# A loop of four turns written out, and unread products in five waits of TensorE

## The chip, the core and the metric

The kernel runs on one core of a Trainium2 chip. The metric is the device time of one execution in microseconds. Five engines work side by side and meet at semaphores: TensorE (PE, its weight loads shown as PEld), VectorE (DVE), ScalarE (ACT), GpSimd (POOL) and SyncE (SP), which issues the DMAs here. TensorE's clock has two levels in the records, 2.4 and 1.2 GHz; the profile shows the granted share of the full level as PEclk.

## The reference

Eight sequences of 512 rows and 128 columns pass through eight layers, each added to its input behind a layer norm:

```
x = x + attention_a(norm(x))          # 16 heads, causal softmax
x = x + experts(norm(x))              # 8 experts, the best 2 weighted, silu(g) * u
x = x + attention_b(norm(x))
x = x + experts(norm(x))
x = x + linear_attention(norm(x))     # keys and queries divided by their lengths, kq * decay, beta * v
x = x + adapters(norm(x))             # gate on the mean row, the best 2 of 8, gelu bottleneck
x = x + relative_attention(norm(x))   # q.k plus a skewed product with relative embeddings, causal
x = x + adapters(norm(x))
```

All is float32. No sequence reads another, so each takes the same path.

## The kernel before

Weights are loaded and brought into place once, in the first 40 us. Then the sequences are worked in pairs, a and b: a turn is one pair through all eight layers, and there are four turns. All intermediate values stay on the chip. Each engine has its own program for a turn, and in it the order of its work is written out by hand; semaphores that count up within a turn hold the engines together.

The turn is the body of a loop on each engine (`Fori`, lines 474, 645, 924, 1640 and 2156). At its end each engine adds one to `ended` and waits for `started`; SP waits for four of them, clears all semaphores of the turn, adds one to `started`, and goes on with the DMAs of the pair: the store of b, a wait for the stores, the load of the next b. The next a is loaded, and its first norm made, inside the old turn already, over the last adapters of b, so that a turn begins with projections of a (`project`, L1055), which ACT moves to SBUF (L728, L730) and which the first score rows read (L1076); DVE takes their row maxima (L1764).

`fill` (L946) makes products that nobody reads: a 128 x 128 identity against 512 columns in bf16, into a bank that is free at that place. The kernel before has them in the projections and the first pairs of the relative heads, and six behind the end of a turn.

The places that the change touches on TensorE:

- `pe_lin`, linear attention, once for a and once for b. Behind the scores of the first two heads (L1357) come two value products (L1337), and then `states(0)` (L1370), which waits for all key rows and for the values that DVE has scaled (L1922). The scores of the next column wait for DVE's masked scores (L1932). ACT makes the first exponent of a call, for beta, at L779.
- `pe_rel`, relative heads, once for a and once for b. ACT takes the first part of the queries at L690. Heads go in pairs; for each pair three groups of q.k products are made (`qk`, L1544), whose banks DVE empties into the scores with a sum (L2075); transposes for the row maxima (L1555) and of the probabilities (L1570) stand between.
- `pe_adapters`, the second call of it: the transpose of the gate's weights (`mix_column`, L1444), which ACT copies (L850), and then the bias products (`up_bias`, L1460), which wait for that copy.

Of the kernel before, what the change touches and what calls it, by code (L numbers as in the profile page):

```python
# [38 lines left out]
NC2 = H * DM // P  # L39
# [74 lines left out]
def build(nc, a_x, a_wq, a_wk, a_wv, a_wo, b_wattn, b_wout, m_ws, m_bs, m_wg, m_wu, m_wd,  # L114
# [9 lines left out]
    with ExitStack() as ctx:  # L124
# [163 lines left out]
        set_up = sem("vector_set_up")  # L288
        weights = sem("weights_ready")
        started = sem("turn_started")  # L290
        x_in = [sem(f"x_{n}_loaded") for n in "ab"]
        x_out = sem("x_stored")

# [151 lines left out]
        @block.sync  # L445
        def _(sp):
            with nc.allow_non_contiguous_dma(reason="biases by partition"):
                for dst, src in loads:
                    sp.dma_start(dst, src).then_inc(loaded, 16)
            for m in range(2):  # L450
                sp.dma_start(xs[m][:, :, :], x_rows[m]).then_inc(x_in[m], 16)
            for dst, src in expert_loads:
                sp.dma_start(dst, src).then_inc(experts_in, 16)
            for dst, src in lin_loads:
                sp.dma_start(dst, src).then_inc(lin_in, 16)

            sp.wait_ge(ended, 4)
            sp.sem_clear(turn_sems)
            sp.nop().then_inc(started, 1)

            def turn(b, last):
                sp.wait_ge(x_done, 2 * CALLS - 2)
                sp.dma_start(xs[0][:, :, :], x_rows[0 if last else 2 * b + 2]).then_inc(x_in[0], 16)
                sp.dma_start(out_rows[2 * b], a_out).then_inc(x_out, 16)
                sp.wait_ge(x_done, 2 * CALLS)
                sp.wait_ge(ended, 4)
                sp.sem_clear(turn_sems)
                sp.nop().then_inc(started, 1)
                sp.dma_start(out_rows[2 * b + 1], xs[1][:, :, :]).then_inc(x_out, 16)
                sp.wait_ge(x_out, 32 * b + 32)  # L470
                if not last:
                    sp.dma_start(xs[1][:, :, :], x_rows[2 * b + 3]).then_inc(x_in[1], 16)

            with sp.Fori(0, B // 2 - 1) as b:
                turn(b, False)
            turn(B // 2 - 1, True)


        def attn_call(n):
# [112 lines left out]
        def _(eng):  # L592
# [49 lines left out]
            pool_norm(eng, 0)  # L642
            eng.nop().then_inc(ended, 1)
            eng.wait_ge(started, 1)
            with eng.Fori(0, B // 2) as b:
                eng.memset(max_tile[:, :, :, :], 0.0).then_inc(s_zero, 1)
                pool_attn(eng, 0)
                for n in range(2):
                    pool_norm(eng, moe_call(n) + 1)
                pool_attn(eng, 1)  # L650
                for n in range(2, 4):
                    pool_norm(eng, moe_call(n) + 1)
                for n in range(2):
                    pool_norm(eng, lin_call(n) + 1)
                    pool_lin(eng, n)
                for n in range(2):
                    pool_norm(eng, adapter_call(n) + 1)
                for n in range(2):
                    pool_rel(eng, n)
                    pool_norm(eng, rel_call(n) + 1)  # L660
                for n in range(2, 4):
                    pool_norm(eng, adapter_call(n) + 1)
                eng.nop().then_inc(ended, 1)
                eng.wait_ge(started, b + 2)

        def spread_job(w, at):

# [249 lines left out]
        @block.scalar  # L917
        def _(eng):
            eng.wait_ge(weights, 6)
            act_norm(eng, 0, 6)  # L920
            eng.wait_ge(xnT_ok, 1)
            eng.nop().then_inc(ended, 1)
            eng.wait_ge(started, 1)
            with eng.Fori(0, B // 2) as b:
                act_attn(eng, 0, float(HD) ** -0.5)
                for n in range(2):
                    act_moe(eng, n)
                act_attn(eng, 1, float(P) ** -0.5)
                for n in range(2, 4):
                    act_moe(eng, n)  # L930
                for n in range(2):
                    act_lin(eng, n)
                act_adapters(eng, 0)
                for n in range(2):
                    act_rel(eng, n)
                act_adapters(eng, 2)
                eng.wait_ge(xnT_ok, CALLS)
                eng.nop().then_inc(ended, 1)
                eng.wait_ge(started, b + 2)


        def fill(eng, bk, count):
# [341 lines left out]
        def pe_lin(eng, n):  # L1284
# [129 lines left out]
            for c in range(NC2 + 3):  # L1414
                if c < NC2:
                    scores(c)
                    if c < 2:
                        value_products(NT + 2 * c)
                        value_products(NT + 2 * c + 1)
                    states(c)  # L1420
                if 1 <= c <= NC2:
                    outputs(c - 1)
                if c >= 3:
                    transposes(c - 3)
                if c >= 4:
                    out_rows(c - 4)
# [13 lines left out]
        def pe_adapters(eng, n):  # L1440

            def mix_column(m):
                eng.wait_ge(d_ws, m + 1)
                eng.transpose(bank(6)[0:E, 0:P], gates[m // 2]["w"][:, m % 2, :], ident[:, :]).then_inc(d_wTp, 1)  # L1444

            def down(m):

                for k in range(KD):
                    if k == KD - 1:
                        mix_column(m)  # L1450
                    adapter_down(eng, m, k)

            def out(m, t):
                return bank(4 + m % 2)[:, P * t:P * t + P]

            def up_bias(m):
                eng.wait_ge(d_wTs, m + 1)
                eng.wait_ge(x_done, 2 * adapter_call(n))
                for t in range(NT):
                    eng.matmul(out(m, t), gates[m // 2]["wT"][0:E, m % 2, :], up_b[:, :], start=(t == 0), stop=False,  # L1460
                               skip_group_check=True)

            def up(m, tiles):
                if tiles[0] == 0:
                    eng.wait_ge(d_hs, KD * (m + 1))
                    eng.wait_ge(d_ups, m + 1)
                for t in tiles:
                    for k in range(KD):
                        i = eng.matmul(out(m, t), d_hids[:, m % 2, k, P * t:P * t + P],
                                       gates[m // 2]["up"][:, m % 2, k, :], start=False, stop=(k == KD - 1),  # L1470
                                       skip_group_check=True)
                if t == NT - 1:
                    i.then_inc(d_y, 1)

            if n == 0:
                down(n)
            else:
                mix_column(n)
            up_bias(n)
            if n == 0:  # L1480
                pe_norm(eng, adapter_call(n + 1), 7)
                up(n, (0, 1))
            else:
                up(n, (0,))
                pe_norm(eng, adapter_call(n + 1), 7)
                up(n, (1,))
            eng.wait_ge(xnT_ok, adapter_call(n + 1))
            gate_products(eng, n + 1, 7)
            up(n, (2, 3))
            down(n + 1)  # L1490
            up_bias(n + 1)
            up(n + 1, (0, 1))
            if n == 0:
                pe_norm(eng, adapter_call(n + 1) + 1, 0)
            up(n + 1, (2, 3))
            if n > 0:
                pe_norm(eng, adapter_call(n + 1) + 1, 0)

        def pe_rel(eng, n, w):
# [89 lines left out]
            for i in range(PAIRS + 2):  # L1589
# [19 lines left out]
                    qk(i, 2)  # L1609
                if i >= 4 and i % 2 == 0:  # L1610
                    weigh(i // 2 - 2)
                if i >= 2:
                    columns(2 * i - 3)
            weigh(NG - 1)
# [13 lines left out]
        def _(eng):  # L1628
# [8 lines left out]
            pe_norm(eng, 0, 6)  # L1637
            eng.nop().then_inc(ended, 1)
            eng.wait_ge(started, 1)
            with eng.Fori(0, B // 2) as b:  # L1640
                pe_attn(eng, 0, w_a)
                for n in range(2):
                    pe_moe(eng, n)
                pe_attn(eng, 1, w_b)
                for n in range(2, 4):
                    pe_moe(eng, n)
                for n in range(2):
                    pe_lin(eng, n)
                pe_adapters(eng, 0)
                for n in range(2):  # L1650
                    pe_rel(eng, n, w_r)
                pe_adapters(eng, 2)
                eng.nop().then_inc(ended, 1)
                fill(eng, 3, 6)
                eng.wait_ge(started, b + 2)


        @block.vector
        def _(eng):
# [493 lines left out]
            norm_rows(0)  # L2153
            eng.nop().then_inc(ended, 1)
            eng.wait_ge(started, 1)
            with eng.Fori(0, B // 2) as b:
                steps[0] = 0
                attn(0, 16 * b + 16)
                for n in range(2):
# [9 lines left out]
                adapters(2, 16 * b + 32)  # L2169
                eng.nop().then_inc(ended, 1)  # L2170
                eng.wait_ge(started, b + 2)


# [25 lines left out]
```

## Time and profile before

| | |
|---|---|
| median of 3 runs | 3770.71 us (3769.31 to 3771.27) |
| profiled execution | 3765.51 us |
| its span, first to last instruction | 3763.6 us |
| PE busy | 3535.8 us, 94% |
| DVE, ACT, POOL busy | 61%, 46%, 22% |
| mean granted clock of PE | 0.991 |

Busy times are unions over an engine's instructions; a PE product's end is modelled and holds a tail after its last column. The chain of waits follows the last instruction back through what released each step.

### The profile page before, as it was taken

How to read it: one execution, taken by the hardware profiler on the slowest of the kernel's cores; microseconds unless marked ns; L12 is line 12 of the kernel's file. 1: busy time of each engine (PE TensorE's matmuls, PEld its weight loads, DVE VectorE, ACT ScalarE, POOL GpSimd, SP SyncE). 2: the span in 40 equal slices, each digit the busy share in tenths (PEclk: the TensorE clock that was granted, in tenths of full speed). 3: DMA queues.
4: the chain of work that ended last, by engine and by line, in shares of the span. 5: the costliest groups of instructions: out<-in, count | busy, mean ns of one | idle time of the engine just before them, and what ended most of it. 6: DMA issues, size and time to landing. Idle time of an engine off the chain costs nothing.

```text
span 3763.6 us, 78185 instructions
## 1 busy us (share of the span) xinstructions
PE 3535.8 (94%) x30803; PEld 2396.7 (64%) x30879; DVE 2281.3 (61%) x7482; ACT 1730.3 (46%) x3542; POOL 823.1 (22%) x1374
## 2 busy tenths in 40 slices
PE   6999999988999999998899999999889999999988
PEld 3666667766566666776556566776655656677666
DVE  4546455677554645667755555557676555456776
ACT  3425333476442523356644252335664335234656
POOL 3202023411120302332021030233302102033330
PEclk9999999999999999999999999999999999999999
DMA  3000000000000000000000000000000000000000
GB/s 90 2 1 2 1 1 1 2 2 2 13 1 1 2 1 1 1 2 2 1 13 1 1 2 1 1 1 2 2 1 13 1 1 1 1 1 1 2 2 9
DMA packets 27032, 17.47 MB, mean 5 GB/s; under 512 B 9425, under 2 KB 26274, under 8 KB 26658
## 3 DMA queue, kind: packets, MB, share of 16 engines
q1 hardware_dynamic: 26658, 12.32, 1.2%
q8 instruction: 254, 4.16, 0.5%
q14 instruction: 120, 0.98, 0.1%
HBM read 10.22 MB, written 2.10 MB: 3 GB/s over the span
## 4 chain that ended last, share of the span: by engine, by line
PE 72%; DVE 10%; POOL 7%; ACT 6%; issue 4%; SPq 1%; DVEq 0%; another core or an unknown queue 0%; POOLq 0%
PE banks L1264 9%; PE banks L1231 8%; PE banks L1226 8%; PE banks L1076 5%; PE banks L1115 5%; POOL work L564 5%; PE banks L1130 4%; PE banks L1055 3%; PE banks L1318 3%; PE banks L1570 3%; ACT work L894 2%; ACT work L888 2%; PE banks L1385 2%; PE banks L1583 2%; DVE work L2075 2%
## 5 line engine op out<-in xcount | busy, mean ns | idle before, releaser
L1764 DVE CUSTOM_DVE_ANT_0 work<-banks,mask_row 128x512 f32<-128x512 f32 (+3 forms) x1024 | 433.9, 487 | 277.4 <-PE banks L1076 277.4
L721 ACT ACTIVATE work<-banks 128x512 f32<-128x512 f32 x352 | 209.3, 597 | 654.1 <-PE banks L1226 638.9
L1855 DVE TENSOR_TENSOR work<-work,banks 128x512 f32<-128x512 f32 x352 | 242.0, 688 | 426.4 <-PE banks L1231 404.6
L521 POOL TENSOR_TENSOR rstd<-rstd,half 128x4 f32<-128x4 f32 x65 | 65.6, 1009 | 1915.9 <-DVE rstd L1686 1915.9
L744 ACT ACTIVATE work<-banks 128x384 f32<-128x384 f32 (+1 forms) x768 | 358.8, 534 | 250.5 <-PE banks L1115 250.0
L1115 PE MATMUL banks<-work 32*128 32x512 f32 (+3 forms) x2048 | 443.7, 464 | 6.5 <-DVE work L1764 3.9
L1264 PEld LDWEIGHTS banks<-wd,work 128*128 128x128 f32 (+2 forms) x4096 | 355.0, 189 | 135.3 <-issue 131.4
L1076 PE MATMUL banks<-work 32*128 32x384 f32 (+3 forms) x2048 | 406.1, 457 | 11.9 <-ACT work L730 6.4
L1264 PE MATMUL banks<-wd,work 128*128 128x128 f32 (+2 forms) x4096 | 365.8, 278 | 0.0
L532 POOL TENSOR_SCALAR_AFFINE_SELECT work<-work 128x128 f32<-128x128 f32 (+1 forms) x768 | 253.4, 333 | 457.8 <-ACT work L744 434.5
L1076 PEld LDWEIGHTS banks<-work 32*128 32x128 f32 x2048 | 218.1, 184 | 116.2 <-issue 78.2
L1115 PEld LDWEIGHTS banks<-work 32*128 32x128 f32 x2048 | 243.0, 183 | 76.7 <-ACT work L744 39.4
L888 ACT ACTIVATE work<-work 128x512 f32<-128x512 f32 (+3 forms) x512 | 244.6, 553 | 86.4 <-DVE work L2091 86.4
L2075 DVE TENSOR_TENSOR work<-work,banks 128x512 f32<-128x512 f32 (+1 forms) x384 | 211.8, 593 | 73.4 <-PE banks L1544 51.0
L1570 PE MATMUL banks<-ident,work 128*128 128x128 f32 x1280 | 198.4, 287 | 44.9 <-ACT work L894 44.9
L2085 DVE CUSTOM_DVE_ANT_0 work<-banks,mask_row 128x512 f32<-128x512 f32 (+3 forms) x512 | 224.2, 486 | 21.8 <-PE banks L1555 21.8
L894 ACT ACTIVATE work<-banks 128x512 f32<-128x512 f32 (+1 forms) x384 | 187.8, 524 | 84.1 <-PE banks L1570 79.4
L1521 PEld LDWEIGHTS banks<-work,relT 128*128 128x128 bf16 x6144 | 187.4, 98 | 24.4 <-DVE work L2061 12.1
L1570 PEld LDWEIGHTS banks<-ident,work 128*128 128x128 f32 x1280 | 139.8, 143 | 94.7 <-ACT work L894 75.2
L1521 PE MATMUL banks<-work,relT 128*128 128x64 bf16 x6144 | 190.8, 193 | 7.8 <-POOL work L541 5.4
L564 POOL TENSOR_SCALAR_AFFINE_SELECT work<-work 128x256 f32<-128x256 f32 x256 | 179.8, 741 | 24.7 <-DVE work L2061 24.7
L1231 PE MATMUL banks<-xnT_a,wu 128*128 128x512 f32 x352 | 181.4, 597 | 2.0 <-DVE work L1855 2.0
(321 smaller groups left out, 6541.4 us busy)
## 6 DMA issues: line engine op xcount, KB each, us to landing
x_a<-in_L_attn_a_x_dram SPq DMA_DIRECT2D x5, 256.0 KB, 3.0
x_b<-in_L_attn_a_x_dram SPq DMA_DIRECT2D x4, 256.0 KB, 3.4
wg<-in_L_ffn_Wg_dram SPq DMA_DIRECT2D x2, 512.0 KB
wu<-in_L_ffn_Wu_dram SPq DMA_DIRECT2D x2, 512.0 KB
wd<-in_L_ffn_Wd_dram SPq DMA_DIRECT2D x16, 64.0 KB
out_dram<-work SPq DMA_DIRECT2D x4, 256.0 KB, 3.1
out_dram<-x_b SPq DMA_DIRECT2D x4, 256.0 KB, 3.7
wk_l<-in_L_attn_a_Wk_dram SPq DMA_DIRECT2D x1, 512.0 KB, 3.6
```

Source lines behind the costliest of these rows:

```text
L564: eng.affine_select(out=v, in_=v, compare_op=ALU.is_gt, fill=0.0, base=IC * c, pattern=[[0, H], [1, IC]], channel_multiplier=-1).then_inc( ...
L744: eng.activation(prob4[:, g % 2, hh, C_AT[j]:C_AT[j] + C_N[j]], bank(column_bank(c))[:, 0:C_N[j]], ACT.Exp).then_inc(s_exp, 1)
L888: eng.activation(v, v, ACT.Exp, bias=r_neg_max[:, h % RING, t:t + 1]).then_inc(r_p, 1)
L1076: m = eng.matmul(bank(row_bank(("row", k)))[:, col:col + N], q4[own, g % NG, P * t:P * t + P], k4[own, g % NG, 0:N], start=True, stop=True)
L1115: m = eng.matmul(bank(column_bank(c))[:, col:col + N], k4[own, g % NG, P * s:P * s + P], q4[own, g % NG, P * s:T], start=True, stop=True)
L1226: eng.matmul(bank(i % 2), wg[:, i, :], xnTs[n % 2][:, :], start=True, stop=True).then_inc(m_g, 1)
L1231: eng.matmul(bank(2 + i % 2), wu[:, i, :], xnTs[n % 2][:, :], start=True, stop=True).then_inc(m_u, 1)
L1264: m = eng.matmul(bank(expert_bank(e))[:, P * t:P * t + P], hidden[row:row + rows, i % HSLOTS, P * t:P * t + P], wd[row:row + rows, i, :], ...
L1521: m = eng.matmul(bank(k % 4)[:, 64 * (q % 8):64 * (q % 8) + 64], relT[:, rp, first:first + P], q_masked[c % 2][:, qp, q % IC, :], start=(g ...
L1570: m = eng.transpose(bank(5 + k % 2)[:, P * (b - first):P * (b - first) + P], r_prob[:, h % RING, ROW_AT[t] + P * s:ROW_AT[t] + P * s + P], ...
L1764: m = eng.tensor_tensor_reduce(out=summed[:, k % 2, col:col + N], in0=bank(bk)[:, col:col + N], in1=mask_row[:, T - N:T], scale=1.0, scala ...
L2075: eng.tensor_tensor(v, v, bank(r)[:, 0:JOB_N[j]], ALU.add).then_inc(r_sum, 1)
```

## The change

The loop over turns is written out on all five engines: four copies of the turn stand behind one another, with constants where a register counted. Behind the wait for `started` each of the four compute engines has a new empty instruction that adds one to a new semaphore, `entered`, which nobody waits for. Unread products are added at five places, and at the end of a turn there are four instead of six.

```diff
+        entered = sem("turn_entered")
...
-            with sp.Fori(0, B // 2 - 1) as b:
-                turn(b, False)
-            turn(B // 2 - 1, True)
+            for b in range(B // 2):
+                turn(b, b == B // 2 - 1)
...
-            with eng.Fori(0, B // 2) as b:          # POOL, ACT, PE and DVE alike
+            for b in range(B // 2):
...
                 eng.wait_ge(started, b + 2)
+                eng.nop().then_inc(entered, 1)
...
                         value_products(NT + 2 * c + 1)     # pe_lin
+                    if c == 0:
+                        eng.wait_ge(l_kr, NC2 * n + NC2)
+                        fill(eng, 2, 5)
                     states(c)
+                    if c == 0:
+                        fill(eng, 3, 3)
...
                 mix_column(n)                              # pe_adapters, second call
+                fill(eng, 7, 4)
             up_bias(n)
...
                     weigh(i // 2 - 2)                      # pe_rel, pairs
+                if i < 2:
+                    fill(eng, 7, (3, 6)[i])
                 if i >= 2:
                     columns(2 * i - 3)
...
                 eng.nop().then_inc(ended, 1)               # PE, end of a turn
-                fill(eng, 3, 6)
+                fill(eng, 3, 4)
                 eng.wait_ge(started, b + 2)
```

## Rows read from the trace of the kernel before

**Rows 1.** The page: DMA queues; the chain that ended last, by engine.

```profile
q8 instruction: 254, 4.16, 0.5%
...
PE 72%; DVE 10%; POOL 7%; ACT 6%; issue 4%; SPq 1%; DVEq 0%; another core or an unknown queue 0%; POOLq 0%
```

**Rows 2.** Windows at low clock, first, two, last, sum: busy (count), PEclk, DMA, GB/s.

```profile
631.24:634.65 3.41, 3.41 (x15) 1.96 (x12) 3.21 (x8) 0.28 (x1) 1.17 (x2) 0.50 0.00 0
...
972.57:979.40 6.83, 6.05 (x30) 1.10 (x22) 1.92 (x6) 1.73 (x3) 0.00 (x0) 0.50 0.13 37
...
1904.41:1907.82 3.41, 3.02 (x16) 0.68 (x16) 0.00 (x0) 1.23 (x2) 0.00 (x0) 0.50 0.29 82
...
3744.20:3751.02 6.82, 6.77 (x30) 6.41 (x30) 4.39 (x20) 3.56 (x5) 0.00 (x0) 0.50 0.00 0
sum 64.81, PE 62.57 PEld 44.09 DVE 44.49 ACT 22.12 POOL 8.60; mean PE 4.47 PEld 3.15 DVE 3.18 ACT 1.58 POOL 0.61
```

**Rows 3.** Line L1640, PE's loop: its jump, ns minimum/median/maximum.

```profile
L1640 PEldq COMPARE_BRANCH  x4: 83/3702/3987, 967.3 to 3761.0; - x4
```

**Rows 4.** Time line, start of turn 4: start us, us, engine line, [idle before <-releaser].

```profile
2831.09 0.95 POOL L646 MEMSET work<- 128x1024 f32 x1 [2.94 <-SPq L467]
...
2834.52 1.07 PE L1055 MATMUL banks<-xnT_a,spaced_q_a 128*32 128x512 f32 x8 [3.54 <-issue]
...
2838.51 0.69 DVE L1764 CUSTOM_DVE_ANT_0 work<-banks,mask_row 128x512 f32<-128x512 f32 x1 [8.62 <-PE banks L1076]
```

**Rows 5.** Time line, starts of turns 2 and 3.

```profile
971.29 1.06 PE L1055 MATMUL banks<-xnT_a,spaced_q_a 128*32 128x512 f32 x8 [3.84 <-issue]
...
976.72 0.69 DVE L1764 CUSTOM_DVE_ANT_0 work<-banks,mask_row 128x512 f32<-128x512 f32 x1 [10.35 <-PE banks L1076]
...
1904.80 1.94 PE L1055 MATMUL banks<-xnT_a,spaced_q_a 128*32 128x512 f32 x8 [3.92 <-issue]
...
1910.27 0.69 DVE L1764 CUSTOM_DVE_ANT_0 work<-banks,mask_row 128x512 f32<-128x512 f32 x1 [10.34 <-PE banks L1076]
```

**Rows 6.** Time line, start of turn 1.

```profile
41.03 0.95 POOL L646 MEMSET work<- 128x1024 f32 x1 [10.47 <-SPq L458]
41.06 1.93 PE L1055 MATMUL banks<-xnT_a,spaced_q_a 128*32 128x512 f32 x8 [8.82 <-SPq L458]
...
46.57 0.69 DVE L1764 CUSTOM_DVE_ANT_0 work<-banks,mask_row 128x512 f32<-128x512 f32 x1 [14.86 <-PE banks L1076]
```

**Rows 7.** Time line of ACT, turns 1 and 2: first instruction of four calls each.

```profile
511.59 0.22 ACT L779 ACTIVATE work<-banks 128x64 f32<-128x64 f32 x1 [2.44 <-PE banks L1291]
...
595.52 0.22 ACT L779 ACTIVATE work<-banks 128x64 f32<-128x64 f32 x1 [0.75 <-PE banks L1291]
...
699.72 0.60 ACT L690 ACTIVATE work<-banks 128x512 bf16<-128x512 f32 x1 [2.05 <-PE banks L960]
...
819.55 0.60 ACT L690 ACTIVATE work<-banks 128x512 bf16<-128x512 f32 x1 [0.43 <-PE banks L960]
...
1443.13 0.23 ACT L779 ACTIVATE work<-banks 128x64 f32<-128x64 f32 x1 [2.44 <-PE banks L1291]
...
1529.11 0.23 ACT L779 ACTIVATE work<-banks 128x64 f32<-128x64 f32 x1 [0.75 <-PE banks L1291]
...
1632.72 0.60 ACT L690 ACTIVATE work<-banks 128x512 bf16<-128x512 f32 x1 [2.05 <-PE banks L960]
...
1751.58 0.60 ACT L690 ACTIVATE work<-banks 128x512 bf16<-128x512 f32 x1 [0.43 <-PE banks L960]
```

**Rows 8.** Time line of PE, turn 1: the five waits, and products of `fill`.

```profile
544.75 0.94 PE L1370 MATMUL banks<-work 128*128 128x128 f32 x6 [1.49 <-DVE work L1922]
...
546.55 1.16 PE L1357 MATMUL banks<-work 64*128 64x128 f32 x16 [0.86 <-DVE work L1932]
...
743.11 1.47 PE L946 MATMUL banks<-relT,identb 128*128 128x512 bf16 x6
744.56 0.28 PE L1544 MATMUL banks<-work 48*128 48x256 bf16 x2
745.69 0.39 PE L1544 MATMUL banks<-work 48*128 48x512 bf16 x2 [0.85 <-DVE work L2075]
...
752.25 0.39 PE L1544 MATMUL banks<-work 48*128 48x512 bf16 x2 [1.46 <-DVE work L2075]
...
946.78 0.27 PE L1444 MATMUL banks<-ident,work 128*8 128x128 f32 x1
947.88 1.37 PE L1460 MATMUL banks<-up_b,work 8*128 8x128 f32 x8 [0.83 <-ACT work L850]
```

More of the change, by code:

```diff
@@ L923, in _ @@
             eng.wait_ge(started, 1)
-            with eng.Fori(0, B // 2) as b:
+            for b in range(B // 2):
                 act_attn(eng, 0, float(HD) ** -0.5)
@@ L939, in _ @@
                 eng.wait_ge(started, b + 2)
+                eng.nop().then_inc(entered, 1)
         def fill(eng, bk, count):
@@ L1639, in _ @@
             eng.wait_ge(started, 1)
-            with eng.Fori(0, B // 2) as b:
+            for b in range(B // 2):
                 pe_attn(eng, 0, w_a)
@@ L1653, in _ @@
                 eng.nop().then_inc(ended, 1)
-                fill(eng, 3, 6)
+                fill(eng, 3, 4)
                 eng.wait_ge(started, b + 2)
+                eng.nop().then_inc(entered, 1)
         @block.vector
@@ L2155, in _ @@
             eng.wait_ge(started, 1)
-            with eng.Fori(0, B // 2) as b:
+            for b in range(B // 2):
                 steps[0] = 0
@@ L2171, in _ @@
                 eng.wait_ge(started, b + 2)
+                eng.nop().then_inc(entered, 1)
 _INS = ['L0_attn_a_x', 'L0_attn_a_Wq', 'L0_attn_a_Wk', 'L0_attn_a_Wv', 'L0_attn_a_Wo', 'L0_attn_b_W_attn',
```

## The prediction

> **What bounds the kernel now.** I read the chain of waits first: matrix products (PE) make 72% of it, and nothing else comes near [rows 1]. So the question for each edit is only what it does to PE's time line. Then the windows with their granted clock. The clock is at its full level, 2.4 GHz, except in fourteen short stretches, 64.81 us together, where it is at half, 1.2 GHz; PE is busy for 62.57 us of them [rows 2]. By position, four of the fourteen lie in linear attention behind the first states, four in the first pairs of the relative heads, four in the last adapters, and two just behind the jump back to the start of a turn. Before each of them PE had idled or had done little. In linear attention and in the relative heads only one call of two is hit, so the same work stands in the trace at both levels, and the difference is the price. The third view is the time line around the end of a turn, the fourth the time line at the five places where products are added.
>
> All sums are made on the profiled execution, 3765.51 us with a span of 3763.6. The median of the runs is 3770.71, 5.2 us more; I come back to that.
>
> **Part 1, the loop written out.** Removed: the jump of each engine from the end of a turn to its start, three times. PE's own jump instruction at L1640 took 83 ns when it fell through and 3702 to 3987 ns when it jumped [rows 3]. The time line says the same: POOL begins turn 4 at 2831.09, PE's first product comes at 2834.52 behind 3.54 us of idle time that no other engine explains ("issue") [rows 4]. In turns 2 and 3 that idle time is 3.84 and 3.92 us [rows 5]. Turn 1 has no jump before it: there PE begins 0.03 us behind POOL [rows 6]. 3.54 + 3.84 + 3.92 = 11.3 us; about 0.1 us each stays for the start signal and the new empty instruction. I take 11.0 us. The bounds: 10.2 us (3 x 3.4, PE starting with POOL in each turn as in turn 4), and 11.9 us (three jumps at the largest of [rows 3]). ACT jumps too, and loads its function table at the start of a turn; that lies beside the eight products that PE makes first (1.07 us, [rows 4]), so at most 0.2 us a turn comes to light. DVE and POOL wait for PE there. SP keeps its order: the store of the second output, the wait for it and the load of the next x_b come behind the start signal as now. That load is read first by a norm behind row job 26, many products later, so PE's earlier start does not meet it. The `entered` signals have no waiter; what stands behind them is the first instruction of the turn.
>
> Behind the jump: from PE's first product to DVE's first row maximum it is 3.99 us in turn 4 [rows 4], but 5.43 and 5.47 us in turns 2 and 3 [rows 5], where the clock is at half [rows 2]: 1.44 + 1.48 = 2.9 us. In turn 2 the low stretch is twice as long and takes more: from the first row maximum to the first beta of linear attention it is 1443.13 - 976.72 = 466.41 us against 511.59 - 46.57 = 465.02 in turn 1, 1.4 us more [rows 5 to 7]. Without the idle time of the jump, I expect neither stretch. Sum 4.3 us; bounds 0 (they stay) and 4.3. The products at the end of a turn go from six to four, 2 x 0.24 us less [rows 8]; they end before the start signal either way, and with the gap gone nothing else needs them: 0.
>
> Part 1: 11.0 + 4.3 = 15.3 us.
>
> **Part 2, the unread products.** Price of one: six of the same kind start at 743.11 and the next product at 744.56, 1.45 / 6 = 0.24 us [rows 8]. What hides them is idle time that PE has anyway [rows 8]:
> - Linear attention: five before the states of column 0 (1.2 us) where PE waits 1.49 us for DVE's scaled values; three behind them (0.72 us) where it waits 0.86 us for DVE's masked scores.
> - Relative heads: three (0.72 us) into a wait of 0.85 us, six (1.45 us) into 1.46 us; both wait for DVE's sums.
> - Last adapters: four (0.97 us) into 0.83 us of idle time behind the small transpose, whose own modelled tail of 0.27 us can be used too.
> So none is on the path. The bound from above is 0.1 us at each of the nine places that a turn passes (two calls of four, one of one), 4 x 9 x 0.1 = 3.6 us. If the cover is gone (DVE comes earlier), each late product costs its 0.24 us. The wait for all key rows that is put in front of the first five is the one that the states have already; DVE copies the keys before it scales values, so it is met first, and only the states stand behind it.
>
> What they can give back is the low clock, by place, from the same work in two turns [rows 7]:
> - Linear attention of sequence a, beta to beta: 595.52 - 511.59 = 83.93 us in turn 1 at full clock, 1529.11 - 1443.13 = 85.98 in turn 2 with a double stretch: 2.05 us.
> - From beta of sequence b to the first query part of the relative heads: 699.72 - 595.52 = 104.20 in turn 1 (low once), 1632.72 - 1529.11 = 103.61 in turn 2 (full): 0.6 us.
> - Relative heads of a: 819.55 - 699.72 = 119.83 in turn 1 (low), 1751.58 - 1632.72 = 118.86 in turn 2 (full): 1.0 us. The second call has the same stretch in the other two turns, and I take the same 1.0.
> Turns 3 and 4 repeat 1 and 2, so 2 x (2.05 + 0.6 + 1.0 + 1.0) = 9.3 us. The last adapters are low in all four turns, so nothing stands beside them; between 0 and 1.0 us each (the nearest rows, those above) I take 0.4, since their path waits for DVE's norm and gate most of the time: 1.6 us. The fills there are the shortest against what is missing, so this term is the least sure.
>
> Part 2: 9.3 + 1.6 = 10.9 us; bounds -3.6 (the clock as now, and all of the 3.6 us come to light) and 13.3.
>
> **A page against the rows.** Of the jump, [rows 3] show 3.7 us. The Trainium skill (Advanced Engine Details and Errata, Control Flow Timing) gives a compare-and-branch about 108 ns; by it the three jumps would be worth 0.3 us. The trace agrees only for the one that falls through (83 ns). Of the clock, [rows 7] show 0.6 to 1.0 us for a single low stretch. The Trainium skill (TensorE: Matmul & The Clock Gate, Terms) puts the penalty at the low time times the share of the clock that is missing, half here; by it the fourteen would hold about 32 us, where I count 4.3 + 10.9. The rows decide for the smaller price, because in these stretches PE waits for DVE in part.
>
> **Sum.** 15.3 + 10.9 = 26.2 us off 3765.51: 3739.3. The other runs of the kernel before lie 5.2 us over its profiled execution. The low stretches need not fall on the same calls in each execution, and where more of them fall, the change has more to take; I leave half of the 5.2 in: 3742 us for the median.
>
> **Rivals.**
> - Low stretches move instead of going. All turns get shorter, so they fall on other calls or thin places, and as many are met as now. For it: one call of two escapes now, so place in time counts. Against it: the added products fill most of the idle time in front of them. Then only the jumps count: 3770.71 - 11.0 = 3760; with part of the clock kept, 3750 to 3760.
> - The jump is not the cost. If what PE waits for at a turn's start is its next instructions, and a straight program must wait for them too, part 1 gives the 0.3 us of three short jumps, and part 2 gives 9.3 to 10.9: 3760 to 3761 from the median. For it: 4.16 MB of instructions come by a queue of their own [rows 1], in a program that loops too. Against it: inside a turn no such stop is seen, and turn 1 starts without one [rows 6].
> - Each low stretch costs half its length: 64.81 / 2 = 32.4 us given back instead of 15.2, so 3765.51 - 11.0 - 32.4 = 3722. Against it the differences of [rows 7].
> - Slower: the unread products take the path. There are 16 in linear attention, 18 in the relative heads, 4 in the adapters a turn, less 2: 36 x 4 = 144, at 0.24 us 34.6 us. If all of them delay what stands behind, and no clock comes back, 34.6 - 11.0 = 23.6 us slower, 3794. It decides from the point where over 11 us of the 34.6 come to light, a third. Against it each wait of [rows 8] that is as long as what is put in. Were PE at half clock there, each product would take twice as long, and a part would show; that is how it could start.
>
> **Chances.** Forecast (3732 to 3750) 0.72; stretches move (3750 to 3760) 0.14; the jump is not the cost 0.05; half of each stretch (under 3732) 0.06; slower 0.03. Range 3732 to 3756: it leaves out the two far cases and the weak end of the second and third, under 2 in 10. What can be told from no change is 0.2%, 7.5 us: faster means under 3763.2. All but the last case are: faster 0.94; the mild end of the last and a small part of the third: same 0.03; slower 0.03.
>
> **What would show it.** Part 1: no idle time of 3.5 us marked "issue" before PE's first product of turns 2 to 4, that product within 0.3 us of POOL's first instruction, and 3.99 us from it to the first row maximum in all three. Part 2: beta to beta 83.9 us in all turns, relative heads 118.9 for both calls, mean clock above 0.995, and waits at the five places shorter by the products put in. I am wrong if turns 2 to 4 still begin with a stop of PE, if the products behind the added ones start later than in the full-clock turns of now, or if as many microseconds at 1.2 GHz are left elsewhere.

## The result and the profile after

The changed kernel takes 3739.1 us in the median (3734.03 to 3743.69, 4 runs), the kernel before beside it 3770.01 (3764.59 to 3771.27, 4 runs): a ratio of 0.992, 95% interval 0.9903 to 0.9938, 30.9 us less. The forecast was 3742.0 (3732 to 3756). The profiled execution took 3741.89 us with a span of 3740.2, which is 23.4 us less than the span before; the steps below are counted between these two.

The page after: the queue of instructions and the chain that ended last, by engine.

```profile
q8 instruction: 248, 4.06, 0.5%
...
PE 70%; DVE 11%; POOL 7%; ACT 6%; issue 5%; SPq 1%; DVEq 0%; another core or an unknown queue 0%; POOLq 0%
```

PE bounds it as before. The straight program fetches no more by this queue than the loop did: 4.06 MB against 4.16 [rows 1].

Time line after, starts of turns 2 and 4.

```profile
965.66 1.07 PE L1057 MATMUL banks<-xnT_a,spaced_q_a 128*32 128x512 f32 x8 [0.27 <-SPq L468]
965.67 0.95 POOL L646 MEMSET work<- 128x1024 f32 x1 [2.68 <-SPq L468]
...
969.65 0.69 DVE L1775 CUSTOM_DVE_ANT_0 work<-banks,mask_row 128x512 f32<-128x512 f32 x1 [4.92 <-PE banks L1078]
...
2812.60 1.07 PE L1057 MATMUL banks<-xnT_a,spaced_q_a 128*32 128x512 f32 x8 [0.23 <-SPq L468]
2812.61 0.95 POOL L646 MEMSET work<- 128x1024 f32 x1 [2.64 <-SPq L468]
...
2816.59 0.69 DVE L1775 CUSTOM_DVE_ANT_0 work<-banks,mask_row 128x512 f32<-128x512 f32 x1 [4.88 <-PE banks L1078]
```

The "issue" of 3.5 to 3.9 us [rows 4, 5] is gone: PE begins with POOL, and the first row maximum comes 3.99 us later (1.07 us for the eight products, so full clock).

ACT's marks after, turns 1 and 2, against [rows 7].

```profile
512.74 0.22 ACT L780 ACTIVATE work<-banks 128x64 f32<-128x64 f32 x1 [2.44 <-PE banks L1293]
...
596.67 0.22 ACT L780 ACTIVATE work<-banks 128x64 f32<-128x64 f32 x1 [0.75 <-PE banks L1293]
...
700.27 0.60 ACT L691 ACTIVATE work<-banks 128x512 bf16<-128x512 f32 x1 [2.05 <-PE banks L962]
...
818.77 0.60 ACT L691 ACTIVATE work<-banks 128x512 bf16<-128x512 f32 x1 [0.43 <-PE banks L962]
...
1434.65 0.22 ACT L780 ACTIVATE work<-banks 128x64 f32<-128x64 f32 x1 [2.44 <-PE banks L1293]
...
1518.57 0.22 ACT L780 ACTIVATE work<-banks 128x64 f32<-128x64 f32 x1 [0.75 <-PE banks L1293]
...
1622.17 0.60 ACT L691 ACTIVATE work<-banks 128x512 bf16<-128x512 f32 x1 [2.05 <-PE banks L962]
...
1740.67 0.60 ACT L691 ACTIVATE work<-banks 128x512 bf16<-128x512 f32 x1 [0.43 <-PE banks L962]
```

Beta to beta is 83.93 and 83.92 us, from beta of b to the relative heads 103.60 in both turns, the relative heads of a 118.50 in both. At these marks the two turns no longer differ.

PE's time line after, turn 1, at the places of [rows 8].

```profile
544.24 1.24 PE L948 MATMUL banks<-relT,identb 128*128 128x512 bf16 x5
...
545.90 0.94 PE L1372 MATMUL banks<-work 128*128 128x128 f32 x6 [0.42 <-DVE work L1933]
546.67 0.81 PE L948 MATMUL banks<-relT,identb 128*128 128x512 bf16 x3
547.70 1.16 PE L1359 MATMUL banks<-work 64*128 64x128 f32 x16 [0.22 <-DVE work L1943]
...
745.88 0.39 PE L1552 MATMUL banks<-work 48*128 48x512 bf16 x2
...
752.44 0.39 PE L1552 MATMUL banks<-work 48*128 48x512 bf16 x2
...
946.10 1.03 PE L948 MATMUL banks<-relT,identb 128*128 128x512 bf16 x4
947.09 1.15 PE L1467 MATMUL banks<-up_b,work 8*128 8x128 f32 x8
```

The added products fill the waits: 1.49 us became 0.42, 0.86 became 0.22, and the relative heads' 0.85 and 1.46 and the adapters' 0.83 are full. The products behind start no later against ACT's marks.

Windows at low clock after, all four inside turns: columns as in [rows 2].

```profile
1987.13:1990.54 3.41, 3.41 (x22) 1.23 (x20) 2.51 (x15) 0.47 (x2) 1.17 (x3) 0.50 0.00 0
2222.65:2226.06 3.41, 3.41 (x19) 1.45 (x21) 2.51 (x15) 0.58 (x2) 0.96 (x3) 0.50 0.00 0
2912.14:2915.56 3.42, 3.42 (x22) 1.26 (x20) 2.52 (x15) 0.48 (x2) 1.16 (x3) 0.50 0.00 0
3147.66:3151.07 3.41, 3.41 (x19) 1.49 (x21) 2.52 (x15) 0.59 (x2) 0.93 (x3) 0.50 0.00 0
sum 13.65, PE 13.65 PEld 5.43 DVE 10.06 ACT 2.13 POOL 4.21; mean PE 3.41 PEld 1.36 DVE 2.51 ACT 0.53 POOL 1.05
```

13.65 us instead of 64.81 [rows 2], and in a new place: the end of the attention scores of turns 3 and 4, where the kernel before had none. From the first row maximum to the first beta these turns take 468.17 and 468.16 us, turn 2 takes 464.99: each stretch costs 1.6 us.

### The profile page after: what moved, and what is told of

The parts are those of the page before. It is cut to its first block, busy times and chain, and to the rows that moved or that the text cites. A ratio compares the mean times of both kernels' runs of the same rounds, so it can differ in the third digit from the quotient of the medians.

```text
span 3740.2 us, 78448 instructions
## 1 busy us (share of the span) xinstructions
PE 3556.2 (95%) x31023; PEld 2392.1 (64%) x31023; DVE 2277.5 (61%) x7482; ACT 1728.5 (46%) x3541; POOL 824.2 (22%) x1374
## 3 DMA queue, kind: packets, MB, share of 16 engines
q8 instruction: 248, 4.06, 0.5%
## 4 chain that ended last, share of the span: by engine, by line
PE 70%; DVE 11%; POOL 7%; ACT 6%; issue 5%; SPq 1%; DVEq 0%; another core or an unknown queue 0%; POOLq 0%
PE banks L1266 9%; PE banks L1233 8%; PE banks L1228 8%; PE banks L1078 5%; PE banks L1117 5%; POOL work L564 5%; PE banks L1132 4%; PE banks L1057 3%; PE banks L1320 3%; PE banks L1578 3%; ACT work L895 2%; ACT work L889 2%; PE banks L1591 2%; DVE work L2086 2%; PE banks L1387 2%
## 5 line engine op out<-in xcount | busy, mean ns | idle before, releaser
L2086 DVE TENSOR_TENSOR work<-work,banks 128x512 f32<-128x512 f32 (+1 forms) x384 | 211.6, 592 | 71.6 <-PE banks L1552 50.6
```

The lines of the kernel that those rows point to most:

```text
L2086: eng.tensor_tensor(v, v, bank(r)[:, 0:JOB_N[j]], ALU.add).then_inc(r_sum, 1)
```

## Experiments

Where two turns or kernels are compared, the marks are the same instructions as in the rows: POOL's first, PE's first, first row maximum, beta, first query part, gate exponents.

**The products alone, the loop kept.**

```diff
-            for b in range(B // 2):                 # all engines
+            with eng.Fori(0, B // 2) as b:
...
-                eng.nop().then_inc(entered, 1)
```

> The unread products alone; the loop over turns stays as before. My theory (the jump and the clock are two separate gains): the idle time marked issue at the starts of turns 2 to 4 stays at 3.5 to 3.9 us; the work between turns' marks becomes that of the changed kernel: beta to beta 83.9 us and relative heads 118.5 us in all turns; low stretches stay behind the jumps. Time 11 to 16 us under the kernel before, about 3756. Rival 1 (low stretches only move): 0 to 4 us under it, with as much low clock as before, elsewhere. Rival 2 (the unread products take the path): slower by up to 24 us, and the products behind them start later than in the full-clock turns of the kernel before.

Measured: 3756.75 us (3754.08 to 3759.36), ratio 0.9969 (0.9959 to 0.998) to 3768.72: 12.0 less. PE begins 3.46, 4.09 and 3.61 us behind POOL in turns 2 to 4, and reaches the first row maximum in 5.60 to 5.97 us. Linear attention (83.90, 103.59) and relative heads of b (121.23) are those of the changed kernel; the relative heads of a are 118.87, not 118.50. From the first beta of a turn to the turn's end the four turns take 13.4 us less than in the kernel before, against 15.6 in the changed kernel, so in the loop the products alone bring most of part 2. The jump stays, and the low clock now stands behind all three jumps, where it stood behind two.

**The loop written out alone, none of the products.**

```diff
-                    if c == 0:                      # pe_lin
-                        eng.wait_ge(l_kr, NC2 * n + NC2)
-                        fill(eng, 2, 5)
...
-                        fill(eng, 3, 3)
...
-                fill(eng, 7, 4)                     # pe_adapters
...
-                    fill(eng, 7, (3, 6)[i])         # pe_rel
...
-                fill(eng, 3, 4)                     # end of a turn
+                fill(eng, 3, 6)
```

> Four turns written out; none of the five places has its products, six stand at the end of a turn. My theory: PE starts each turn with POOL, no idle time marked issue there (10.9 us less over three turns), 4.0 us from there to the first row maximum; low stretches stay in linear attention, relative heads and the last adapters, on one call of two or more. Time 11 to 16 us under the kernel before, about 3756. Rival 1 (jump is not the cost): at most 1 us less from the turns' starts; a stop of some 3.5 us would be found there as before. Together with the other half the two gains should add up to 27 to 31 us; if they don't, one is needed for the other.

Measured: 3743.91 us (3741.76 to 3746.33), ratio 0.9935 (0.9919 to 0.9952): 24.8 less, more than any theory had. PE begins 0.08 to 0.12 us behind POOL, the first row maximum follows in 4.00 us. Without the products the low stretches stay many, twelve of 58.0 us together in the turns. Seven of them lie at the places and in the turns of before (four in the last adapters, two in linear attention, one in the relative heads), one in linear attention of another turn, and four in the attention layers, where before only those behind the jump lay. Windows of two of them (columns as above):

```profile
293.92:304.12 10.20, 10.20 (x60) 7.70 (x53) 8.87 (x48) 5.60 (x11) 4.09 (x12) 0.50 0.00 1
...
3321.54:3328.34 6.80, 6.41 (x24) 4.12 (x25) 6.49 (x15) 1.40 (x3) 2.09 (x3) 0.50 0.00 0
```

The second lies in linear attention of a, where beta to beta takes 85.97 us in this turn alone (before in two); the first lies in the attention scores. Of the places of part 2, linear attention of b is hit in two turns (104.15 and 104.17 us), the relative heads of a in one (119.51), those of b in none: less than before, and without any product. The halves give 24.8 and 12.0 us, together 36.8, while both at once give 30.9 (26.9 in the second measurement below); span against span it is 19.0 and 8.7, together 27.7, and 23.4 at once. From the first beta of a turn to its end the loop written out alone takes 10.8 us less over four turns, the products alone 13.4, both 15.6: in large part the same microseconds come from either half. Where the low clock falls changes with what runs before, so what products "bring" depends on the kernel around them.

**Two turns in each of two passes.**

```diff
-            for b in range(B // 2):                 # ACT, DVE, PE, POOL
+            with eng.Fori(0, B // 4) as half_b:
+              for odd in range(2):
+                b = 2 * half_b + odd
```

> As the changed kernel, but a loop of two passes with two turns written out in each, so one jump is left, between turns 2 and 3 (SP keeps its loop over the turns). My theory: idle time of 3.5 to 4.0 us marked issue before PE's first product of turn 3 alone, none before turns 2 and 4, where PE starts with POOL; 3.7 to 5.2 us over the changed kernel (the upper end if a low stretch follows the jump): 3743 to 3745. Rival (it is the length of the straight program, or the fetching of instructions, not the jump): turns 2 and 4 differ from those of the changed kernel too, or turn 3 shows no stop.

Measured: 3748.85 us (3746.28 to 3750.65), ratio 0.9948 (0.9931 to 0.9965): 9.8 over the changed kernel, 6.9 over its second measurement below, and more than the 3743 to 3745 expected. Time line, start of turn 3, the only one behind a jump:

```profile
1896.81 0.95 POOL L649 MEMSET work<- 128x1024 f32 x1 [6.46 <-issue]
1897.70 1.93 PE L1062 MATMUL banks<-xnT_a,spaced_q_a 128*32 128x512 f32 x8 [4.95 <-issue]
...
1904.37 0.69 DVE L1782 CUSTOM_DVE_ANT_0 work<-banks,mask_row 128x512 f32<-128x512 f32 x1 [12.27 <-PE banks L1083]
```

Turns 2 and 4 begin without a stop; turn 2 takes 468.28 us to beta, with two low stretches in its attention scores like those of turns 3 and 4 of the changed kernel. Turn 3 begins 16.59 us behind the last gate where turns 2 and 4 take 12.8, PE another 0.88 later, and at half clock (1.93 us for eight products) the row maximum takes 6.67 us instead of 4.0: 3.8 + 0.9 + 2.7 = 7.4 us for one jump. That the stop belongs to the jump is shown; its size in the looped kernel is not carried over, here POOL stops too.

**PE alone written out, the other engines in a loop.**

```diff
-            for b in range(B // 2):                 # POOL, ACT, DVE; SP likewise
+            with eng.Fori(0, B // 2) as b:
```

> The unread products stay and PE's program is written out; ACT, DVE, POOL and SP keep their loops. My theory (each engine's own jump holds it up, and PE's is only the longest): PE's first product comes with POOL's first instruction, but ACT jumps for 2.8 us and then loads its table for 1.3, so its first move out of the banks, and with it the first row maximum, comes only some 0.8 us earlier than with the loop: from POOL's first instruction to the first row maximum 6.5 to 7.0 us, against 4.0 in the changed kernel and 7.4 with the loop at full clock. Time 1 to 4 us under the kernel with the unread products alone: 3753 to 3756. Rival (PE's jump is all): 4.0 to 4.3 us to the first row maximum, and 3740 to 3743.

Measured: 3755.35 us (3752.12 to 3758.85), ratio 0.9967 (0.9955 to 0.9979). Of the six runs three take 3752.1 to 3752.4 us and three 3758.3 to 3758.9, so the median says little; the profiled one is of the first three. Time line, start of turn 4:

```profile
2822.57 1.06 PE L1058 MATMUL banks<-xnT_a,spaced_q_a 128*32 128x512 f32 x8 [0.23 <-SPq L468]
2822.96 0.95 POOL L647 MEMSET work<- 128x1024 f32 x1 [3.02 <-SPq L468]
...
2825.18 1.28 ACT L730 ACT_TABLE_LOAD   x1 [3.08 <-issue]
...
2827.71 1.13 PE L1079 MATMUL banks<-work 32*128 32x512 f32 x6 [3.21 <-ACT work L732]
...
2828.98 0.69 DVE L1776 CUSTOM_DVE_ANT_0 work<-banks,mask_row 128x512 f32<-128x512 f32 x1 [7.30 <-PE banks L1079]
```

PE starts at once, and its score rows then wait 3.21 us for ACT, whose own jump (3.08 us of "issue") and table load (1.28 us) stand in the way. From POOL's first instruction to the first row maximum turns 2 to 4 take 6.98, 6.63 and 6.02 us, about as expected, against 9.05 to 9.78 in the looped kernel with the products and 3.99 in the changed one: PE alone brings about half. In turns 2 and 3 part of it is lost again in low stretches behind (469.43 and 466.17 us to beta instead of 465.0). The jump had to go on both engines; before, ACT's lay hidden beside PE's.

**Twice as many products.**

```diff
-                        fill(eng, 2, 5)
+                        fill(eng, 2, 10)
...
-                        fill(eng, 3, 3)
+                        fill(eng, 3, 6)
...
-                fill(eng, 7, 4)
+                fill(eng, 7, 8)
...
-                    fill(eng, 7, (3, 6)[i])
+                    fill(eng, 7, (6, 12)[i])
```

> The changed kernel with twice the unread products at the five places (16 per linear attention call instead of 8, 18 per relative heads call instead of 9, 8 in the adapters instead of 4). My theory (the first half just fills the waits, one product is 0.24 us): what is over comes to light, per turn about 0.75 + 0.35 us in each linear attention, 0.4 + 1.2 in each relative heads, 0.85 in the adapters, 6.2 us a turn if nothing catches it up: beta to beta 84.5 to 85.0 us instead of 83.9, relative heads 119.5 to 120.1 instead of 118.5, and 12 to 25 us over the changed kernel. Rival (idle time there is much longer than the trace says, or the products cost nothing): the marks stay, and the time is 3736 to 3742.

Measured: 3750.14 us (3749.41 and 3750.88), ratio 0.995 (0.9932 to 0.9969), 8 to 11 over the changed kernel, where 12 to 25 were expected. Beta to beta stays 83.94 and gate to gate 13.19: eight more products in linear attention and four more in the adapters are hidden whole, where the expectation had some of them come to light. The relative heads pay: from 118.50 to about 120.0 us for a, and from 121.23 to between 122.8 and 123.1 for b. PE's time line, relative heads of a, turn 1:

```profile
746.06 1.47 PE L948 MATMUL banks<-relT,identb 128*128 128x512 bf16 x6
747.47 0.39 PE L1552 MATMUL banks<-work 48*128 48x512 bf16 x2
```

Six instead of three stand 1.47 us before the next q.k products with no wait left between. Nine more at 0.24 us are 2.2, of which 1.5 come to light: there the count was close to the largest that the waits hold.

**Two products more, at the end of the attention scores**, where the low clock was left.

```diff
                 if c % ROWS4 == 0:                  # score_columns, pe_attn
                     eng.wait_ge(s_shift, GROUPS * p + g + 1)
+                if c == WIDE:
+                    eng.wait_ge(a_cols, GROUPS * p + g)
+                    fill(eng, 7, 2)
                 if WIDE <= c < WIDE + 2:
                     eng.wait_ge(s_max, JOBS * (p + 1))
```

> The changed kernel with two more unread products in each attention layer, in the wait for the last row maxima (score columns of job 81), where PE idles 0.49 us. It is the place ahead of the four low stretches that the changed kernel's profiled execution still has (turns 3 and 4, two each, 1.6 us each). My theory (little work of PE ahead of a stretch brings the low clock): no low stretch inside a turn, mean clock 0.999 or 1.0 in nearly every execution, and the median comes down to the fastest of the changed kernel: 3734 to 3736, 3 to 5 us under it; in turns without a low stretch no time is added (0.48 us into 0.49 us). Rival: what decides is something else (the stretches come at a set distance in time): low stretches stay, of the same number, and the time is that of the changed kernel, 3739, or up to 4 us over it if the products come to light (8 x 0.48).

Measured: 3735.27 us (3734.19 to 3736.0), ratio 0.9915 (0.9898 to 0.9931). PE's time line in turn 3, first the changed kernel, then this one:

```profile
1985.78 0.93 PE L1117 MATMUL banks<-work 32*128 32x256 f32 x8 [0.49 <-DVE work L1775]
...
1988.10 2.90 PE L1132 MATMUL banks<-work,values 128*32 128x512 f32 x16
```

```profile
1984.47 0.60 PE L948 MATMUL banks<-relT,identb 128*128 128x512 bf16 x2
1985.02 0.93 PE L1120 MATMUL banks<-work 32*128 32x256 f32 x8
...
1986.90 1.71 PE L1135 MATMUL banks<-work,values 128*32 128x512 f32 x16
```

The two products lie in the wait of 0.49 us; the sixteen value products behind take 1.71 us instead of 2.90. All four turns take 464.93 to 464.99 us to beta, so nothing is added. One stretch is left in the turns, in the relative heads of b of turn 1, at 0.7 us (121.90 against 121.23). The mean clock is 1.0 in two of the four runs and 0.996 and 0.997 in the others, where the expectation had 0.999 or 1.0 in nearly all.

**Both again, side by side.** The changed kernel:

> The changed kernel itself, once more, beside the next kernel on the same chip. Both theories: 3734 to 3744 us, its fastest run near 3734; my theory (what is left over 3734 are low stretches at the end of the attention scores) expects a spread of 5 us or more between its runs.

and the one with the two products more:

> The changed kernel with two more unread products in each attention layer, again. My theory: 3734 to 3736 us in nearly all runs, 2 to 5 us under the changed kernel in the median and with a spread of 2 us. Rival (the first four runs were lucky in where the stretches fell): median and spread of the changed kernel.

Measured: 3741.97 us (3738.51 to 3744.96, 5 runs), ratio 0.9927 (0.9914 to 0.9941), and 3735.14 us (3733.38 to 3740.18, 5 runs), ratio 0.9915 (0.9901 to 0.9928). The changed kernel has its low stretches at 1986.96, 2222.48, 2911.97 and 3147.49 again, and one at 293.95; the other has none in the turns behind 43.62 us, where the low clock of the program's start ends. In medians the second is 6.8 us shorter (3.8 in the first measurement), the best of all that ran; with one run of five at 3740.18, which overlaps, the size is not settled. Two expectations missed: the changed kernel's fastest run is 3738.51, not near 3734, and the second kernel's runs spread over 6.8 us, not 2.

**The last adapters without their four.**

```diff
                 mix_column(n)
-                fill(eng, 7, 4)
```

> The changed kernel without the four unread products behind the gate's weights in the last adapters; nothing else differs. Theory A (these four keep the clock up there): a 3.41 us stretch at 1.2 GHz comes back in the last adapters of most turns; from the first gate exponent to the second it is 13.5 to 13.9 us instead of 13.19, and from the second to POOL's next turn 12.9 instead of 12.48; the time is 2 to 5 us over the 3739.1 to 3742.0 of the changed kernel: 3742 to 3746. Rival (the clock there was raised by the work ahead, or the products cost what they give): 13.19 stays and the time is within 1.5 us of the changed kernel's.

Measured: 3743.88 us (3740.8 to 3747.25, 4 runs), ratio 0.9933 (0.9916 to 0.9951), 1.9 to 4.8 over the two medians of the changed kernel, with runs that overlap; the profiled execution, 3740.8, is not longer than those of the changed kernel. Windows at low clock in the last adapters, two of the four, one in each turn:

```profile
948.30:955.10 6.80, 6.75 (x30) 6.33 (x31) 4.37 (x20) 3.56 (x5) 0.00 (x0) 0.50 0.00 0
...
2794.80:2798.20 3.40, 3.14 (x14) 2.56 (x13) 1.93 (x6) 1.80 (x2) 0.00 (x0) 0.51 0.00 0
```

From the first gate exponent of the last adapters to the turn's end the turns take 1.08, 0.36, 0.21 and 0.09 us more than in the changed kernel: 1.7 us in all, 2.2 against its second profile. The first exponent to the second takes 13.3 to 13.7 us, near the 13.5 to 13.9 expected; the stretch behind grows in turn 1 alone. That these four products keep the clock up there is shown, and their worth is near the 1.6 us counted; the total alone would not show it.

**The 0.36 us of the relative heads of a: two shifts.** In the looped kernel with the products, 8 and 24 empty instructions of DVE at a turn's start:

```diff
             with eng.Fori(0, B // 2) as b:          # DVE
+                for _ in range(8):                  # 24 in the second
+                    eng.nop()
                 steps[0] = 0
```

> The loop with all unread products, and eight empty instructions of DVE at the start of each turn, where it waits for PE anyway: all that DVE does behind them stands eight instructions later in its program. Theory A (the 0.36 us at DVE's first sum of the relative heads hang on where these instructions lie in DVE's program): from the first query part of call a to that of call b it is 118.50 us instead of 118.87. Rival (the 0.36 us come from something else in a looped turn): 118.87 stays, whatever the shift. The total is the 3756.8 of the looped kernel with the products, or up to 1.4 us less by A.

> As the one with eight, with twenty-four empty instructions. Theory A: the result may differ from that with eight, either 118.50 or 118.87, since the place is another again. Rival: 118.87 in both.

Measured: 118.92 to 118.93 us in every turn of both, 3758.23 and 3759.66 us in one run each. So it does not hang on where DVE's instructions lie by these amounts, and the first theory falls. What is left is told at the end.

## Why the prediction was right

The parts, predicted against measured, profiled execution against profiled execution:

- **The jump, 11.0.** POOL to PE in turns 2 to 4: 3.68 + 3.81 + 3.43 became zero, 10.9 us. PE's three jumps took 3797, 3987 and 3606 ns; the 3702 of [rows 3] is the median of four durations and none of them. POOL's own jump, about 0.3 us in each of three turns (2.94 us idle before its first instruction in [rows 4], 2.64 after), was not counted: 0.9 more. Two engines had to be freed, not one, as PE alone showed (6.02 us to the first row maximum in turn 4 instead of 3.99); the prediction said that ACT comes to light by at most 0.2 us, which held because ACT's jump went too.
- **The clock behind the jump, 4.3.** 1.44 + 1.48 to the first row maximum, and 1.42 in turn 2 up to beta: 4.3.
- **Linear attention and relative heads, 9.3.** Beta to beta 4.1 (predicted 4.1), beta to relative heads 1.24 (1.2), relative heads of b 2.05 (2.0). For a it is 3.35 against 2.0: the extra 1.4 us is 0.36 in each of four turns, also where the clock was full before, so it is not the clock. Without it the part is 9.3 us.
- **Last adapters, 1.6.** From their first gate exponent on, 3.9 us less than before, POOL's 0.9 apart: the term was too small by 2.3. Taking the four products away again costs only 1.7 to 2.2, and the loop written out without any product is 3.2 us better there than the kernel before, POOL's 0.9 apart, with a low stretch in each turn. So the rest came with the other parts of the change; in the kernel without these four, one of the four stretches is 6.8 us long, where two were before. By what way it came is open.
- **Not predicted: a loss of 8.1 us.** Low stretches moved into the attention scores of turns 3 and 4, 6.3 us. That is the first rival, "stretches move instead of going", in part: four new ones for fourteen old. The other 1.8 us is turn 1, where the clock of this execution rose late (last section); it starts 0.65 us earlier, though.

So 10.9 + 0.9 + 4.3 + 4.1 + 1.24 + 2.05 + 3.35 + 3.9 = 30.7 us came in, 6.3 + 1.8 went out, 0.65 came at the start: 23.3 of the 23.4. The forecast's sum was 26.2. That it came so near is in part luck: about 4.6 us that it had not counted stood against 8.1 that it had not seen coming. The half of 5.2 us left in for other executions was not needed: the sum alone gave 3739.3, and the median is 3739.1, with four executions from 3743.69 us at a clock of 0.994 to 3734.03 at 1.000 (3741.97 in the second measurement).

The other rivals fall. "The jump is not the cost" (3760): the loop written out alone gives 24.8 us. "Each stretch costs half its length": a stretch of 3.41 us cost 1.6 us in the attention scores, 0.7 to 1.0 in the relative heads, 0.6 in linear attention and 0.1 to 0.4 in the adapters. The Trainium skill (TensorE: Matmul & The Clock Gate, Terms) would have half of 3.41, an estimate of 1.7 us, each time; in the attention scores the trace agrees. The smaller prices are not explained by PE waiting inside the stretch, as the prediction had it: in the first window of [rows 2], in linear attention, PE is busy for 3.41 of 3.41 us. The same products of the kernel before, behind that stretch in turn 1 and at full clock in turn 2:

```profile
635.25 0.83 PE L1370 MATMUL banks<-work 128*128 128x128 f32 x6
...
1567.20 0.83 PE L1370 MATMUL banks<-work 128*128 128x128 f32 x6
```

They come 39.73 us behind beta of b in turn 1 and 38.09 in turn 2 [rows 7], so 1.64 us are lost by then; at the first query part 0.6 are left. Here the full half is lost, and 1.0 us is caught up behind the stretch.

"The unread products take the path" (3794): doubled, they cost 1.5 us a call in the relative heads and nothing elsewhere; as they were, no place grew.

Right for a partly wrong reason is the split. Written out alone, the loop brought 24.8 us where the sum gave part 1 15.3. Between the two profiled executions, on which the sum was made, it is 19.0: 10.8 of them lie behind the first beta of each turn, at the places of part 2, without one of its products (POOL's 0.9 and the 1.4 of the relative heads of a among them). The prediction treated the two parts as terms that add; they meet in where the low clock falls.

Of the jump the Trainium skill (Runtime: NRT & Kernel Launch, Instruction fetch mechanics) says that a taken branch to a target outside the window of instructions at hand waits for a fetch. The stops behind every jump back and at none of the straight program's turns agree with it. Instruction transfers at the start of turn 2, first of the kernel before from 967.3 to 971.2 us (two queues), then of the changed kernel from 965.6 to 969.7:

```profile
q14 instruction: 4, 0.03, 3.8%
q8 instruction: 1, 0.02, 2.3%
```

```profile
q14 instruction: 1, 0.01, 0.5%
```

In turns 3 and 4 it is five and four against none. So instructions are fetched in each stop; that the engine waits for these transfers and for nothing else, no run here shows by itself.

## What to carry to other kernels

In a long loop body, look at the first instruction of each pass on every engine: "issue" of some microseconds is the price of the jump, and the next engine's jump hides behind the one on the path, so write out all of them or expect a part. For the clock, count the same work in turns that were and were not hit, and fill each wait of PE up to its length; beyond it the products were still hidden in linear attention and the adapters here, and cost 1.5 us a call in the relative heads. After that, list the low windows again: some come back elsewhere, and two more products a place gave 4 to 7 us there.

## What the runs showed of the hardware

- The clock fell where PE hardly idled. Before the stretches at the end of the attention scores PE had made products most of which have 32 rows (32x128 to 32x512), with one wait of 0.49 us; with two 128x512 products in that wait the clock stayed at 2.4 GHz there in both profiled executions. But in turn 2 of the changed kernel the same products with a wait of 0.48 us (at 1063.87 us) stand at full clock. Whether the wait or the few rows matter was not separated, and why turns 3 and 4 are hit and turn 2 is not is open.
- The relative heads of a take 118.50 us in straight code and 118.85 to 118.94 in a loop; with two turns in a pass, the first copy has 118.85 and the second 118.50. DVE's time line of the kernel with two turns in a pass, turn 1 and then turn 2: its first sum, behind POOL's last mask.

```profile
743.22 1.28 DVE L2093 TENSOR_TENSOR work<-work,banks 128x512 f32<-128x512 f32 x2 [2.87 <-POOL work L565]
```

```profile
1668.65 1.28 DVE L2093 TENSOR_TENSOR work<-work,banks 128x512 f32<-128x512 f32 x2 [2.52 <-POOL work L565]
```

  The wait is 0.35 us longer in the first. It is not POOL's: its last mask ends at 742.63 and 1668.42 us, and DVE's own instructions that wait for the masks (L2086) and then for PE (L2089) follow, in turn 1 and in turn 2, at:

```profile
L2086 DVEq EVENT_SEMAPHORE  x1: 50/50/50, 742.7 to 742.7; - x1
...
L2089 DVEq EVENT_SEMAPHORE  x1: 50/50/50, 743.1 to 743.1; - x1
...
L2086 DVEq EVENT_SEMAPHORE  x1: 50/50/50, 1668.5 to 1668.5; - x1
...
L2089 DVEq EVENT_SEMAPHORE  x1: 50/50/50, 1668.6 to 1668.6; - x1
```

  They start 0.45 us apart in the first and 0.10 in the second, and PE's products were long done. So the time is lost between two neighbouring instructions of DVE. With PE's program written out and the other loops kept it stays (118.93 us), and shifting DVE's program by 8 and 24 instructions did not move it. The cause is open.
- PE's first products of the program run at half clock, also where the record does not say so. In turn 1 of the changed kernel eight take 1.94 us though PEclk reads 1.00, and eight at 46.84 us still 1.79, where the kernel with two products more has 1.07 at 46.46 us. The trace of this execution has no entry of the clock ahead of 48.36 us. In the kernel with two turns in a pass it has one, and the clock is low until 50.13 us:

```profile
41.00:50.00 9.00, 8.16 (x34) 1.79 (x38) 1.92 (x6) 3.04 (x4) 0.95 (x1) 0.50 0.50 169
```

  There, too, eight products take 1.93 us. From PE's first product to the first row maximum turn 1 takes 5.37 us where the record has the clock rise at 43.62 us, and 6.66 to 6.71 where its first full-clock entry is at 48.36 us or later. That is the 1.8 us of turn 1, and it differs from execution to execution.
- A single jump stopped PE for 3.4 to 4.1 us in the loop of four, ACT for 3.1 to 3.5, POOL for 0.3 to 0.4; in the loop of two passes POOL stood 6.46 us and PE 4.95.
